# A graph network kernel: the last stage's weights split inside layer 3, and layer 3's rows not stored

## The chip, the cores and the metric

The kernel runs on one core of one Trainium2 chip. The metric is the device time of one execution in microseconds (us). The engines are PE (TensorE, matmuls), PEld (its weight loads), DVE (VectorE), ACT (ScalarE), POOL (GpSimd) and SP (SyncE, which here only issues DMAs and waits). SPq stands for SP's own instruction queue.

## The reference

`x` has 10000 rows of 1024 float32 values; `src` and `dst` are 12500 edges. An attention block comes first, whose result is added to `x` and normalised to give a row that is kept as `x1b`. Then comes a residual network on 256 wide rows `h`, three times

```
agg = segment_sum(h[src], dst)
z   = relu((h + agg) @ Wa + ba) @ Wb + bb
h   = h + relu(layernorm(z, ng, nb))
```

and at the end

```
delta = relu(h @ Wd1 + bd1) @ Wd2 + bd2       # Wd1: 256x512, Wd2: 512x1024
y     = layernorm(x + delta, out_g, out_b)
out   = layernorm(x + y)
```

All of it is float32. A matmul of float32 in the fast format is made of three products: each operand is taken apart in a high part (a cast to fp32r) and a low part (the value less the high part), and hi*hi, hi*lo and lo*hi are summed.

## The kernel before

The program is a row of stages. Each stage is a block with a program per engine, and ends with barriers of all engines that also clear its semaphores; the waits that an engine has at its end are waits before those barriers. The stages are: placing the edges, the attention's inputs, scores and sums, the network's inputs (`network_inputs`), then for each of three layers a sum over neighbours (`add_neighbours`, L1519) and the layer itself (`layer`, L1643), and last `network_outputs` (L1867). The rows are padded to 10240: 20 groups of 512, each of four tiles of 128.

**The rows.** `env.rows` holds all 10240 rows of the network in SBUF. A neighbour sum adds the gathered rows to it, and a layer reads it by transposing (L1729) and writes the new rows into it (L1861). Since the next neighbour sum gathers from HBM, SP also stores each group to `h_rows` (L1696), and at the layer's end waits for all 20 stores (L1699). After layer 3 nothing reads `h_rows` any more, but the store is made for all three layers.

**A layer.** Work goes by group, in steps g = 0 to 19 and two more. In step g PE makes the first product of group g + 1 (L1710, `first`), transposes group g + 2 (`turn`), and makes the second product of group g, a tile at a time, into two PSUM banks in turn (L1721, `second`). ACT splits off the high parts (L1766, L1767), copies the transposes (L1760) and squares the tiles (L1787). DVE, in order within step g: the gain of group g - 1 (L1842, L1844), the low part of group g + 1 in two halves (`rest_a`, L1814), the four bias additions `plus` (L1835), which free the PSUM banks, and the row write of group g - 2 (L1861). POOL adds a bias to the four tiles that the gain has left (L1800). SP loads each group's old rows four groups ahead (L1693). On SP, DVE and ACT the steps are a hardware loop over four at a time between written-out ends (`run`, L103); PE's steps are all written out.

**The last stage.** Its weights Wd1 and Wd2 are needed as high and low parts, 1024 (Wd1) and 4096 (Wd2) elements a partition each. SP issues six loads (L1940 to L1946): Wd1 into the buffers of the x1b tiles, Wd2 into those of the results, the column bd1, and bd2, out_g and out_b each broadcast to all partitions. DVE, ACT and POOL all wait for the six (`weights_in`). DVE then takes the two weights apart (L2095 to L2099, semaphore `split`), while ACT copies the high part of the transposed rows (`part_h`, L2038) and POOL makes a bias (L1971). The low part of the transposed rows is DVE's (`rest_h`, L2105) and comes behind the weights on its queue. There is one PSUM buffer for the transposes, so PE can transpose group 1 only when `rest_h` of group 0 has read it (L2003 to L2011). SP loads the first x1b tile only when the weights have been taken apart, as it lies where Wd1 had lain (L1946, L1954).

After that the stage goes by tile: PE makes one quarter of the product with Wd1 for the next group (`first`, into `d_ps`, L1990) and the product with Wd2 of this tile (`second`, into `delta_ps`, L1999), both through the helper at L1925. ACT and DVE take the first product apart (L2044, L2045, L2109), DVE adds x1b (L2128) and makes the two layer norms with ACT, POOL makes `x1o` from the x1b tile and the bias (L1980), and SP loads x1b tiles two ahead (L1954) and stores results (L1959).

Of the kernel before, what the change touches and what calls it, by code (L numbers as in the profile page):

```python
# [1615 lines left out]

def layer_weights(nc, ctx, number):

    w = Env()

    def sb(name, shape):
        return ctx.enter_context(nc.sbuf_tensor(f"weights{number}_{name}", shape, F32))

    w.wa = sb("wa", [P, KH, HID])
    w.wb = sb("wb", [P, KH, HID])
    w.ba_col = sb("ba_col", [P, KH])
    w.bb_b = sb("bb_b", [P, HID])
    w.ng_b = sb("ng_b", [P, HID])
    w.nb_b = sb("nb_b", [P, HID])
    return w  # L1630
# [11 lines left out]

def layer(nc, env, number, weights, h_dram):  # L1643


    with ExitStack() as ctx:
        stage = Stage(nc, ctx, f"layer{number}")
        sb, ps, sem, done = stage.sb, stage.ps, stage.sem, stage.done
        R = 4
        wa, wb_whole, ba_col, bb_b, ng_b, nb_b = weights.wa, weights.wb, weights.ba_col, weights.bb_b, weights.ng_b, weights.nb_b  # L1650
        wb = [sb(f"wb_{n}", [P, KH, HID], F32R) for n in ("hi", "lo")]
# [4 lines left out]
        z = sb("z", [P, R, SUB, HID])  # L1656
        unread = sb("unread4", [P, SUB, HID])
        square = sb("square4", [P, 2, SUB])
# [4 lines left out]

        split = sem("split4")
        h_in = [sem(f"h4_in{u}") for u in range(R)]
        h_out = sem("h4_out")
# [15 lines left out]
        SPLITS = 8  # L1682

        @block.sync
        def _(sp):
            def rows(g):
                return h_dram[bass.ds(g * GROUP, GROUP), :].rearrange("(s p) d -> p s d", p=P)

            def step(g, u, q):
                if inside(g, T):  # L1690
                    if inside(g - R, T):
                        sp.wait_ge(h_done.sem, h_done.after(g - R))
                    sp.dma_start(h_row[:, u], rows(g)).then_inc(h_in[u], 16)  # L1693
                if inside(g - 3, T):
                    sp.wait_ge(h_done.sem, h_done.after(g - 3))
                    sp.dma_start(rows(g - 3), env.rows[:, bass.ds((g - 3) * SUB, SUB), :]).then_inc(h_out, 16)  # L1696

            run(sp, T, R, 3, step)
            sp.wait_ge(h_out, GROUPS * 16)  # L1699

# [105 lines left out]
        def _(dve):  # L1806
# [22 lines left out]
            for m in range(KH):  # L1829
                rest_a(0, 0, m)  # L1830

            def plus(g, u, s):
                t = g * SUB + s
                dve.wait_ge(z_done.sem, z_done.after(t))
                v.tensor_tensor(z[:, u, s, :], z_ps[s % 2][:, 0:HID], bb_b[:], ALU.add).then_inc(zb_done.sem, 1)  # L1835

            def step(g, u, q):
# [19 lines left out]
                if inside(g - 2, T):  # L1857
                    k, w = g - 2, (u - 2) % R
                    dve.wait_ge(affine_done.sem, affine_done.after(k))
                    dve.wait_ge(h_in[w], (q if u >= 2 else q - 1) * 16 + 16)  # L1860
                    v.scalar_tensor_tensor(env.rows[:, bass.ds(k * SUB, SUB), :], z[:, w], 0.0, h_row[:, w], ALU.max,  # L1861
                                           ALU.add).then_inc(h_done.sem, 1)

            run(dve, T, R, 2, step, last=R)


def network_outputs(nc, env, Wd1, bd1, Wd2, bd2, out_g, out_b, x1b_dram, out):  # L1867


    with ExitStack() as ctx:  # L1870
# [3 lines left out]
        RB = 2  # L1874
        wd1 = [sb(f"wd1_{n}", [P, KH, MID], F32R) for n in ("hi", "lo")]
        wd2 = [sb(f"wd2_{n}", [P, KM, D], F32R) for n in ("hi", "lo")]
        hT = [sb(f"hT_{n}", [P, 2, 2, KH, PAIR], F32R) for n in ("hi", "lo")]
        dT = [sb(f"dT_{n}", [P, 2, KM, GROUP], F32R) for n in ("hi", "lo")]
        bd1_col = sb("bd1_col", [P, KM])
        g_b = sb("g_b", [P, D])  # L1880
# [13 lines left out]
        weights_in = sem("weights_in5")  # L1894
        split = sem("split5")
        bias_done = sem("bias_done5")
# [20 lines left out]
        U = 2 * SUB  # L1917
        LOADS = 6 * 16
        WHOLE = 4

# [17 lines left out]
        def _(sp):  # L1938

            sp.dma_start(x1b[:].rearrange("p s d -> p (s d)")[:, 0:KH * MID], Wd1.rearrange("(k p) n -> p k n", p=P)).then_inc(weights_in, 16)  # L1940
            sp.dma_start(x1o[:], Wd2.rearrange("(k p) n -> p k n", p=P)).then_inc(weights_in, 16)
            with nc.allow_non_contiguous_dma("a column of weights"):
                sp.dma_start(bd1_col[:], bd1.rearrange("(k p) -> p k", p=P)).then_inc(weights_in, 16)
            for to, of in ((x1b[:, 1, :], bd2), (g_b[:], out_g), (bb_b[:], out_b)):
                sp.dma_start(to, of.partition_broadcast(P)).then_inc(weights_in, 16)  # L1945
            sp.wait_ge(split, WHOLE)  # L1946
            sp.wait_ge(bias_done, 1)

# [19 lines left out]
        @block.gpsimd  # L1968
        def _(pool):
            pool.wait_ge(weights_in, LOADS)  # L1970
            nc.gpsimd.tensor_tensor(bb_b[:], bb_b[:], x1b[:, 1, :], ALU.subtract).then_inc(bias_done, 1)  # L1971
            pool.wait_ge(bias_done, 1)
            pool.wait_ge(split, WHOLE)

            def step(t, u, q):
                r = u % RO
                pool.wait_ge(x1b_in[r], turns(u, q) * 16 + 16)
                if not isinstance(t, int) or t >= RO:
                    pool.wait_ge(out_done[r], turns(u, q) * 16)
                nc.gpsimd.tensor_tensor(x1o[:, r, :], x1b[:, u % RB, :], bb_b[:], ALU.add).then_inc(x1o_done.sem, 1)  # L1980

            run(pool, T, U, 0, step)

        @block.tensor
        def _(pe):
# [28 lines left out]
            turn(1)  # L2014
            pe.wait_ge(split, WHOLE)
            for m in range(KM):
# [15 lines left out]
        def _(act):  # L2032
# [29 lines left out]

            act.wait_ge(weights_in, LOADS)
            part_h(0, 0)
# [24 lines left out]
        def _(dve):  # L2089
            v = nc.vector  # L2090
            w_done.open(dve)
            d_lo.open(dve)
            dve.wait_ge(weights_in, LOADS)

            parts = ((wd1, x1b[:].rearrange("p s (k n) -> p (s k) n", n=MID)[:, 0:KH, :]), (wd2, x1o[:]))  # L2095
            for i, (w, whole) in enumerate(parts):
                v.tensor_copy(w[0][:], whole).then_inc(split, 1)  # L2097
                dve.wait_ge(split, 2 * i + 1)
                v.tensor_tensor(w[1][:], whole, w[0][:].bitcast(F32), ALU.subtract).then_inc(split, 1)  # L2099
            inner = Chain(stage, dve, "inner_chain", 2)  # L2100
# [57 lines left out]
def build(nc, x, src, dst, L0_gnn_rms_w, L0_gnn_W_down, L0_gnn_Wl, L0_gnn_Wr, L0_gnn_att, L0_gnn_W_up, L1_gnn_ln_in_g,  # L2158
# [12 lines left out]
    with ExitStack() as ctx:  # L2171
        env = consts(nc, ctx)
        with ExitStack() as tables:
# [12 lines left out]
            for i in range(LAYERS):  # L2186
                with ExitStack() as held:
                    weights = layer_weights(nc, held, i)
                    rows = (L1_gnn_layer_Wa[i], L1_gnn_layer_Wb[i], L1_gnn_layer_ba[i], L1_gnn_layer_bb[i], L1_gnn_layer_ng[i],
                            L1_gnn_layer_nb[i])  # L2190
                    add_neighbours(nc, env, i, h, weights, rows)
                    layer(nc, env, i, weights, h)
            network_outputs(nc, env, L1_gnn_Wd1, L1_gnn_bd1, L1_gnn_Wd2, L1_gnn_bd2, L1_gnn_out_g, L1_gnn_out_b, x1b, out)

# [24 lines left out]
```

## Time and profile before

| what | value |
|---|---|
| median of 3 runs | 3558.21 us (3555.6 to 3561.41) |
| the profiled execution | 3560.74 us |
| its span in the profile | 3559.0 us |
| PE busy over the span | 2906.3 us (82%) |
| DVE, ACT, POOL busy | 2133.7, 1752.3, 1460.0 us |
| granted TensorE clock, mean | 0.925 of full speed |
| moved by DMA | 438.68 MB |
| layer 3, first row load to last row write | 2786.96 to 2950.62 us |
| last stage, from its first instruction | 2954.47 us |

The span is what the profiler saw of one execution; 1.7 us of the execution's time lie outside it. Times in the views are microseconds from the start of the span. A row of a timeline gives the start, the time it covers (for several merged instructions from the first start to the last end), the engine, the line and operation, what is written and read, the number of instructions, and in brackets the engine's idle time before them with what ended it. A granted clock (PEclk) of 1.00 is 2.4 GHz and 0.50 is 1.2 GHz.

### The profile page before, as it was taken

Reading aid. Unit: us, or ns where it says so; the run is one execution under the profiler, and the core shown is the slowest. Engines: PE = TensorE matmul, PEld = TensorE weight load, DVE = VectorE, ACT = ScalarE, POOL = GpSimd, SP = SyncE. Lnnn points to the kernel's source line nnn. Section 1 sums busy time; section 2 is a strip of 40 time slices with the busy share of each in tenths; the row PEclk is TensorE's granted clock in tenths of the full one; section 3 lists DMA queues with packets and bytes.
Section 4 is the critical chain, followed back from the end, with each engine's and each line's share of the span. In section 5 each row is a group of like instructions: output and inputs, shape, how many; then the busy total and the mean of one; then the engine's idle time right before and its main releaser. Section 6 shows DMA issues by size and latency. Waiting matters only on the chain. (4 is left out here: it accounts for less than half of the span.)

```text
span 3559.0 us, 58437 instructions
## 1 busy us (share of the span) xinstructions
PE 2906.3 (82%) x17260; PEld 2426.5 (68%) x17260; DVE 2133.7 (60%) x3866; ACT 1752.3 (49%) x3559; POOL 1460.0 (41%) x1529
## 2 busy tenths in 40 slices
PE   0899982336573999999999978976987895999998
PEld 0799971224353899999999955745655674888887
DVE  7566666778452555555556423742662475777777
ACT  0556640012151444444444445744755673777777
POOL 0677407770181222222222274356347332333332
PEclk9999995557696999999999999999999997999999
DMA  0555534341563333333333232443343343444443
GB/s 7 162 157 157 152 122 136 116 115 42 158 184 108 116 118 118 118 118 119 120 118 118 83 107 88 142 123 102 112 141 106 97 142 118 148 153 149 149 153 137
DMA packets 245997, 438.68 MB, mean 123 GB/s; under 512 B 36572, under 2 KB 165382, under 8 KB 245846
## 3 DMA queue, kind: packets, MB, share of 16 engines
q1 hardware_dynamic: 158966, 288.02, 25.2%
q0 software_dynamic: 29920, 64.64, 6.8%
q10 hardware_dynamic: 56960, 84.07, 6.5%
q8 instruction: 86, 1.41, 0.2%
q14 instruction: 65, 0.53, 0.1%
HBM read 279.34 MB, written 157.06 MB: 123 GB/s over the span
## 5 line engine op out<-in xcount | busy, mean ns | idle before, releaser
L1218 POOL TENSOR_TENSOR mid_x_buf<-mid_x_buf,mid_bd_b 128x256 f32<-128x256 f32 x320 | 238.3, 782 | 655.3 <-ACT mid_xn L1345 655.3
L1980 POOL TENSOR_TENSOR post_x1o<-post_x1b,post_bb_b 128x1024 f32<-128x1024 f32 x80 | 192.4, 2405 | 379.2 <-DMA post_x1b<-x1b_rows 379.2
L1583 PE MATMUL sum_bank<-sum_h_src,sum_sel_l 128*128 x1056 | 265.0, 395 | 94.2 <-SPq L1552 61.4
L1563 POOL DMA_INDIRECT sum_h_src<-h_rows,packed x294 | 283.9, 966 | 89.5 <-issue 83.5
L1800 POOL TENSOR_TENSOR layer_z<-layer_z,weights_nb_b 128x256 f32<-128x256 f32 x240 | 171.7, 748 | 340.0 <-DVE layer_z L1844 340.0
L1583 PEld LDWEIGHTS sum_bank<-sum_h_src,sum_sel_l 128*128 128x128 f32 x1056 | 191.3, 191 | 169.2 <-issue 147.7
L1612 DVE TENSOR_TENSOR sum_sel_l<-iota_row,pointers 128x512 f32<-128x512 f32 x132 | 91.0, 693 | 287.5 <-PE sum_bank L1583 276.3
L1474 DVE TENSOR_TENSOR mid_hidT_lo<-mid_hid,mid_hidT_hi 128x256 fp32r<-128x256 f32 x160 | 89.2, 557 | 246.3 <-ACT mid_hidT_hi L1360 246.3
L1710 PE MATMUL layer_a_ps<-layer_zT,weights_wa 128*128 128x512 f32 x480 | 218.3, 598 | 1.3 <-DVE layer_aT_lo L1814 1.3
L577 DVE TENSOR_TENSOR pre_xT_lo<-pre_xT_ps,pre_xT_hi 128x1024 fp32r<-128x1024 f32 x80 | 98.0, 1224 | 162.6 <-ACT pre_xT_hi L512 162.6
L1163 PE MATMUL mid_w_ps<-mid_xnT_hi,mid_w_hi 128*128 128x256 f32 x1280 | 182.6, 285 | 1.3 <-DVE mid_xnT_lo L1438 0.9
L1163 PE MATMUL mid_w_ps<-mid_xnT_hi,mid_w_lo 128*128 128x256 f32 x1280 | 179.8, 283 | 0.0
L1163 PE MATMUL mid_w_ps<-mid_xnT_lo,mid_w_hi 128*128 128x256 f32 x1280 | 179.7, 283 | 0.0
L1601 ACT ACTIVATE rows<-sum_bank 128x256 f32<-128x256 f32 x237 | 91.0, 384 | 172.7 <-PE sum_bank L1583 171.9
L1925 PE MATMUL post_delta_ps<-post_wd_hi,post_dT_hi 128*128 128x512 f32 x640 | 171.6, 390 | 0.9 <-DVE post_x1o L2148 0.9
L633 POOL DMA_INDIRECT packed_slots<-pre_moves_sb x100 | 121.7, 1217 | 121.8 <-DMA pre_moves_sb<-moves 91.6
L1925 PE MATMUL post_delta_ps<-post_wd_hi,post_dT_lo 128*128 128x512 f32 x640 | 171.2, 389 | 0.0
L1925 PE MATMUL post_delta_ps<-post_wd_lo,post_dT_hi 128*128 128x512 f32 x640 | 171.1, 389 | 0.0
L756 PE MATMUL scores_scoreT_ps<-scores_identb,scores_parts 128*12 128x128 bf16 x100 | 14.8, 303 | 186.6 <-DVEq L864 186.6
L1163 PEld LDWEIGHTS mid_w_ps<-mid_xnT_hi,mid_w_hi 128*128 128x128 f32 x1280 | 164.3, 191 | 2.0 <-DVE mid_xnT_lo L1438 1.4
L1163 PEld LDWEIGHTS mid_w_ps<-mid_xnT_hi,mid_w_lo 128*128 128x128 f32 x1280 | 165.1, 192 | 0.0
L1163 PEld LDWEIGHTS mid_w_ps<-mid_xnT_lo,mid_w_hi 128*128 128x128 f32 x1280 | 165.0, 192 | 0.0
(276 smaller groups left out, 8068.4 us busy)
## 6 DMA issues: line engine op xcount, KB each, us to landing
x1b_rows<-mid_x_buf ACTq DMA_DIRECT2D x80, 512.0 KB, 3.4
post_x1b<-x1b_rows SPq DMA_DIRECT2D x80, 512.0 KB, 3.4
pre_x_buf<-in_x_dram SPq DMA_DIRECT2D x79, 512.0 KB, 3.7
mid_x_buf<-in_x_dram SPq DMA_DIRECT2D x79, 512.0 KB, 3.9
out_dram<-post_x1o SPq DMA_DIRECT2D x78, 512.0 KB, 2.6
layer_h_row<-h_rows SPq DMA_DIRECT2D x60, 512.0 KB, 4.4
h_rows<-rows SPq DMA_DIRECT2D x60, 512.0 KB
scores_prow<-pair_pointers SPq DMA_DIRECT2D x44, 256.0 KB, 3.3
```

The source lines that it names most:

```text
L577: v.tensor_tensor(xT[1][:, u, :, j * P:(j + 1) * P], xT_ps[j][:], xT[0][:, u, :, j * P:(j + 1) * P].bitcast(F32), ALU.subtract).then_inc(x ...
L633: pool.indirect_dma_start(out=table, out_offset=bass.IndirectOffsetOnAxis(ap=moves[:, i, row:row + 1], axis=0), in_=moves[:, i, a:b], in_o ...
L1163: mm = nc.tensor.matmul(out, lhs(a, k), rhs(b, k), start=(a == b == 0 and k == 0), stop=(a == 1 and k == n_k - 1))
L1218: ins = nc.gpsimd.tensor_tensor(x_buf[:, s, n:n + HID], x_buf[:, s, n:n + HID], bd2_b[:, n:n + HID], ALU.add)
L1563: pool.indirect_dma_start(out=h_src[:, i, :], out_offset=None, in_=h_dram, in_offset=bass.IndirectOffsetOnAxis(ap=env.packed[:, i, 0:1], a ...
L1583: nc.tensor.matmul(bank[:, bass.ds(tile & (BANKS - 1), 1), 0:HID], sel[:, k // QUAD % R, u, :], h_src[:, bass.ds(item, 1), :], start=False ...
L1601: nc.scalar.activation(env.rows[:, j, :], bank[:, j % BANKS, 0:HID], ACT.Copy).then_inc(evacuated.sem, 1)
L1612: nc.vector.tensor_tensor(sel[:, b % R], env.iota_row[:, 0:P].unsqueeze(1).broadcast_to([P, QUAD, P]), pointers[:, b * QUAD:(b + 1) * QUAD ...
L1710: mm = nc.tensor.matmul(a_ps[m][:], wa[:, k, m * P:(m + 1) * P], zT[:, u % 2, k, :], start=(k == 0), stop=(k == KH - 1))
L1800: ins = nc.gpsimd.tensor_tensor(z[:, u, s, :], z[:, u, s, :], nb_b[:], ALU.add)
L1925: mm = nc.tensor.matmul(out, lhs(a, k), rhs(b, k), start=(a == b == 0 and k == 0), stop=(a == 1 and k == n_k - 1))
L1980: nc.gpsimd.tensor_tensor(x1o[:, r, :], x1b[:, u % RB, :], bb_b[:], ALU.add).then_inc(x1o_done.sem, 1)
```

## The change

1. The split weights of the last stage and the column bd1 become tensors of their own (`output_weights`), allocated at layer 3 in the place where the last stage had them. So that they can lie there, layer 3's own weights go to the other side of SBUF.
2. In layer 3 SP loads the raw weights in five pieces of 128x1024 (512 KB each): Wd1 is piece 0, and a block of 128 rows of Wd2 each of pieces 1 to 4. They go through three buffers (`raw`). Pieces 0 to 2 and the column are issued at SP's step 1, pieces 3 and 4 at step 8.
3. DVE takes one piece apart at the end of each of its steps 3, 5, 7, 9 and 11, with a cast and a subtraction as before.
4. In layer 3 the new rows are no longer stored to `h_rows`, and SP waits at its end for the column alone.
5. SP's and DVE's programs of layer 3 are written out step by step, where layers 1 and 2 keep the loop.
6. The last stage has three loads left (bd2, out_b, out_g), and only POOL waits for them. bd2 lands in the last result buffer. The waits of ACT, DVE, PE, POOL and SP for weights, for their splitting and (SP) for POOL's bias are gone.
7. In all three layers the unread output of the squares is bf16 instead of float32, and each has five semaphores more.

```diff
-def layer_weights(nc, ctx, number):
+def layer_weights(nc, ctx, number, side):
...
-        return ctx.enter_context(nc.sbuf_tensor(f"weights{number}_{name}", shape, F32))
+        return ctx.enter_context(nc.sbuf_tensor(f"weights{number}_{name}", shape, F32, side=side))
...
+def output_weights(nc, ctx):
+
+    w = Env()
+
+    def sb(name, shape, dt=F32):
+        return ctx.enter_context(nc.sbuf_tensor(f"outputs_{name}", shape, dt))
+
+    w.wd1 = [sb(f"wd1_{n}", [P, KH, MID], F32R) for n in ("hi", "lo")]
+    w.wd2 = [sb(f"wd2_{n}", [P, KM, D], F32R) for n in ("hi", "lo")]
+    w.bd1_col = sb("bd1_col", [P, 16])[:, 0:KM]
+    return w
...
+def layer(nc, env, number, weights, h_dram, outputs=None, output_rows=None):
...
+        RAW = 3
+        APART = (3, 5, 7, 9, 11)
...
-        unread = sb("unread4", [P, SUB, HID])
+        raw = sb("raw", [P, RAW, KH * MID]) if outputs else None
+        unread = sb("unread4", [P, SUB, HID], BF16)
...
+        raw_in = [sem(f"raw_in{i}") for i in range(RAW)]
+        column_in = sem("column_in")
+        raw_apart = sem("raw_apart")
...
+        def piece(i):
+
+            if i == 0:
+                return [w[:].rearrange("p k n -> p (k n)") for w in outputs.wd1]
+            return [w[:, i - 1, :] for w in outputs.wd2]
+
         @block.sync
         def _(sp):
+            def fetch(i):
+                if i >= RAW:
+                    sp.wait_ge(raw_apart, 2 * (i - RAW) + 2)
+                if i == 0:
+                    sp.dma_start(raw[:, 0, :].rearrange("p (k n) -> p k n", n=MID), output_rows[0].rearrange("(k p) n -> p k n", p=P)).then_inc(raw_in[0], 16)
+                else:
+                    sp.dma_start(raw[:, i % RAW, :], output_rows[1][(i - 1) * P:i * P, :]).then_inc(raw_in[i % RAW], 16)
...
-                if inside(g - 3, T):
+                if outputs and g == 1:
+                    for i in range(RAW):
+                        fetch(i)
+                    with nc.allow_non_contiguous_dma("a column of weights"):
+                        sp.dma_start(outputs.bd1_col, output_rows[2].rearrange("(k p) -> p k", p=P)).then_inc(column_in, 16)
+                if outputs and g == 8:
+                    for i in range(RAW, 1 + KM):
+                        fetch(i)
+                if not outputs and inside(g - 3, T):
                     sp.wait_ge(h_done.sem, h_done.after(g - 3))
                     sp.dma_start(rows(g - 3), env.rows[:, bass.ds((g - 3) * SUB, SUB), :]).then_inc(h_out, 16)
 
-            run(sp, T, R, 3, step)
-            sp.wait_ge(h_out, GROUPS * 16)
+            if outputs:
+                for g in range(T + 3):
+                    step(g, g % R, g // R)
+                sp.wait_ge(column_in, 16)
+            else:
+                run(sp, T, R, 3, step)
+                sp.wait_ge(h_out, GROUPS * 16)
...
+            def take_apart(i):
+                hi, lo = piece(i)
+                dve.wait_ge(raw_in[i % RAW], i // RAW * 16 + 16)
+                v.tensor_copy(hi, raw[:, i % RAW, :]).then_inc(raw_apart, 1)
+                dve.wait_ge(raw_apart, 2 * i + 1)
+                v.tensor_tensor(lo, raw[:, i % RAW, :], hi.bitcast(F32), ALU.subtract).then_inc(raw_apart, 1)
...
-
-            run(dve, T, R, 2, step, last=R)
...
+                if outputs and g in APART:
+                    take_apart(APART.index(g))
+
+            if outputs:
+                for g in range(T + 2):
+                    step(g, g % R, g // R)
+            else:
+                run(dve, T, R, 2, step, last=R)
...
+def network_outputs(nc, env, weights, bd2, out_g, out_b, x1b_dram, out):
...
-        wd1 = [sb(f"wd1_{n}", [P, KH, MID], F32R) for n in ("hi", "lo")]
-        wd2 = [sb(f"wd2_{n}", [P, KM, D], F32R) for n in ("hi", "lo")]
+        wd1, wd2, bd1_col = weights.wd1, weights.wd2, weights.bd1_col
...
-        bd1_col = sb("bd1_col", [P, KM])
...
-        LOADS = 6 * 16
-        WHOLE = 4
+        LOADS = 3 * 16
...
-            sp.dma_start(x1b[:].rearrange("p s d -> p (s d)")[:, 0:KH * MID], Wd1.rearrange("(k p) n -> p k n", p=P)).then_inc(weights_in, 16)
-            sp.dma_start(x1o[:], Wd2.rearrange("(k p) n -> p k n", p=P)).then_inc(weights_in, 16)
-            with nc.allow_non_contiguous_dma("a column of weights"):
-                sp.dma_start(bd1_col[:], bd1.rearrange("(k p) -> p k", p=P)).then_inc(weights_in, 16)
-            for to, of in ((x1b[:, 1, :], bd2), (g_b[:], out_g), (bb_b[:], out_b)):
+            for to, of in ((x1o[:, RO - 1, :], bd2), (bb_b[:], out_b), (g_b[:], out_g)):
                 sp.dma_start(to, of.partition_broadcast(P)).then_inc(weights_in, 16)
-            sp.wait_ge(split, WHOLE)
-            sp.wait_ge(bias_done, 1)
...
-            nc.gpsimd.tensor_tensor(bb_b[:], bb_b[:], x1b[:, 1, :], ALU.subtract).then_inc(bias_done, 1)
+            nc.gpsimd.tensor_tensor(bb_b[:], bb_b[:], x1o[:, RO - 1, :], ALU.subtract).then_inc(bias_done, 1)
             pool.wait_ge(bias_done, 1)
-            pool.wait_ge(split, WHOLE)
...
-            pe.wait_ge(split, WHOLE)
...
-            act.wait_ge(weights_in, LOADS)
...
-            dve.wait_ge(weights_in, LOADS)
-
-            parts = ((wd1, x1b[:].rearrange("p s (k n) -> p (s k) n", n=MID)[:, 0:KH, :]), (wd2, x1o[:]))
-            for i, (w, whole) in enumerate(parts):
-                v.tensor_copy(w[0][:], whole).then_inc(split, 1)
-                dve.wait_ge(split, 2 * i + 1)
-                v.tensor_tensor(w[1][:], whole, w[0][:].bitcast(F32), ALU.subtract).then_inc(split, 1)
...
-                    weights = layer_weights(nc, held, i)
+                    weights = layer_weights(nc, held, i, "left" if i < LAYERS - 1 else "right")
...
-                    layer(nc, env, i, weights, h)
-            network_outputs(nc, env, L1_gnn_Wd1, L1_gnn_bd1, L1_gnn_Wd2, L1_gnn_bd2, L1_gnn_out_g, L1_gnn_out_b, x1b, out)
+                    if i == LAYERS - 1:
+                        outputs = output_weights(nc, tables)
+                        layer(nc, env, i, weights, h, outputs, (L1_gnn_Wd1, L1_gnn_Wd2, L1_gnn_bd1))
+                    else:
+                        layer(nc, env, i, weights, h)
+            network_outputs(nc, env, outputs, L1_gnn_bd2, L1_gnn_out_g, L1_gnn_out_b, x1b, out)
```

## Rows read from the trace of the kernel before

**Rows 1.** Busy time by stretch; columns as its first line says
```profile
core 0: us, PE busy (x) PEld busy (x) DVE busy (x) ACT busy (x) POOL busy (x), PEclk, DMA share, GB/s
...
2951.00:2999.00 48.00, 19.57 (x79) 15.62 (x80) 15.70 (x10) 8.25 (x12) 7.57 (x3) 0.63 0.33 121
3000.00:3556.00 556.00, 547.29 (x2478) 453.10 (x2476) 434.58 (x892) 432.84 (x726) 187.67 (x78) 1.00 0.41 148
2957.00:2960.00 3.00, 0.00 (x0) 0.00 (x0) 0.00 (x0) 0.00 (x0) 0.00 (x0) 0.50 0.99 381
...
2800.00:2936.00 136.00, 135.81 (x734) 97.19 (x733) 102.22 (x218) 104.12 (x276) 50.77 (x72) 1.00 0.40 124
```

**Rows 2.** Timeline at the boundary: start us, us, engine, line, operation, idle before
```profile
2949.39 1.23 DVE L1861 SCALAR_TENSOR_TENSOR rows<-layer_z,layer_h_row 128x1024 f32<-128x1024 f32 x1 [2.65 <-POOL layer_z L1800]
2954.47 0.37 SPq L1940 DMA_DIRECT2D post_x1b<-in_L_gnn_Wd_dram  x1
...
2954.51 1.94 PE L2008 MATMUL post_hT_ps<-ident,rows 128*128 128x128 f32 x8 [12.61 <-PEq L162]
...
2969.08 1.03 ACT L2038 ACTIVATE post_hT_hi<-post_hT_ps 128x1024 fp32r<-128x1024 f32 x1 [25.84 <-DMA post_bb_b<-in_L_gnn_out_b_dram]
2969.08 0.69 DVE L2097 CAST post_wd_hi<-post_x1b 128x1024 fp32r<-128x1024 f32 x1 [18.47 <-DMA post_bb_b<-in_L_gnn_out_b_dram]
2969.12 2.85 POOL L1971 TENSOR_TENSOR post_bb_b<-post_bb_b,post_x1b 128x1024 f32<-128x1024 f32 x1 [19.77 <-DMA post_bb_b<-in_L_gnn_out_b_dram]
2969.81 3.25 DVE L2099 TENSOR_TENSOR post_wd_lo<-post_x1b,post_wd_hi 128x1024 fp32r<-128x1024 f32 x1
...
2975.29 4.43 DVE L2099 TENSOR_TENSOR post_wd_lo<-post_x1o,post_wd_hi 128x4096 fp32r<-128x4096 f32 x1
2979.63 1.22 DVE L2105 TENSOR_TENSOR post_hT_lo<-post_hT_ps,post_hT_hi 128x1024 fp32r<-128x1024 f32 x1
...
2980.91 1.97 PE L2008 MATMUL post_hT_ps<-ident,rows 128*128 128x128 f32 x8 [24.45 <-DVE post_hT_lo L2105]
...
2993.36 1.15 PE L1925 MATMUL post_delta_ps<-post_wd_hi,post_dT_hi 128*128 128x512 f32 x4
...
2999.08 1.23 DVE L2128 SCALAR_TENSOR_TENSOR post_delta_ps<-post_delta_ps,post_x1b 128x1024 f32<-128x1024 f32 x1 [5.82 <-PE post_delta_ps L1925]
```

**Rows 3.** Waits of SP between layer 3 and the last stage
```profile
SPq L1646 <- DMA h_rows<-rows: 2.5, 1, 2.5
```

**Rows 4.** Timeline, from the third neighbour sum to layer 3
```profile
2782.99 0.39 ACT L1601 ACTIVATE rows<-sum_bank 128x256 f32<-128x256 f32 x1
2786.96 0.93 SPq L1693 DMA_DIRECT2D layer_h_row<-h_rows  x2
```

**Rows 5.** Timeline of DVE, one step of layer 3
```profile
2840.70 1.21 DVE L1861 SCALAR_TENSOR_TENSOR rows<-layer_z,layer_h_row 128x1024 f32 x1
...
2845.38 0.42 DVE L1835 TENSOR_TENSOR layer_z<-layer_z_ps,weights_bb_b 128x256 f32<-128x256 f32 x1 [1.07 <-PE layer_z_ps L1721]
...
2848.14 1.22 DVE L1861 SCALAR_TENSOR_TENSOR rows<-layer_z,layer_h_row 128x1024 f32 x1
```

**Rows 6.** Timeline of PE, the same step of layer 3
```profile
2845.88 0.48 PE L1721 MATMUL layer_z_ps<-layer_wb_hi,layer_aT_hi 128*128 128x256 f32 x2
```

**Rows 7.** Timeline of POOL around the same step
```profile
2836.36 2.81 POOL L1800 TENSOR_TENSOR layer_z<-layer_z,weights_nb_b 128x256 f32<-128x256 f32 x4 [4.65 <-DVE layer_z L1844]
2843.79 2.83 POOL L1800 TENSOR_TENSOR layer_z<-layer_z,weights_nb_b 128x256 f32<-128x256 f32 x4 [4.62 <-DVE layer_z L1844]
```

**Rows 8.** The chain that ended last: start us, us, what
```profile
2982.88 4.68 PE post_d_ps L1925 x12
...
3005.84 1.36 PE post_d_ps L1925 x6
```

**Rows 9.** Busy time by stretch, single microseconds (columns as in rows 1)
```profile
2945.00:2946.00 1.00, 0.00 (x0) 0.00 (x0) 1.00 (x3) 0.00 (x0) 0.32 (x1) 0.95 0.98 347
2986.00:2987.00 1.00, 1.00 (x4) 0.75 (x3) 0.25 (x1) 0.71 (x2) 1.00 (x1) 0.57 0.00 0
```

More of the change, by code:

```diff
@@ L1640, in load_weights @@
         sp.dma_start(to[:], of.partition_broadcast(P)).then_inc(weights_in, 16)
-def layer(nc, env, number, weights, h_dram):
+def output_weights(nc, ctx):
[7 more added lines that the diff above has]
+def layer(nc, env, number, weights, h_dram, outputs=None, output_rows=None):
     with ExitStack() as ctx:
@@ L1862, in step @@
                                            ALU.add).then_inc(h_done.sem, 1)
-            run(dve, T, R, 2, step, last=R)
-def network_outputs(nc, env, Wd1, bd1, Wd2, bd2, out_g, out_b, x1b_dram, out):
+                if outputs and g in APART:
[6 more added lines that the diff above has]
+def network_outputs(nc, env, weights, bd2, out_g, out_b, x1b_dram, out):
     with ExitStack() as ctx:
@@ L1894, in network_outputs @@
         weights_in = sem("weights_in5")
-        split = sem("split5")
         bias_done = sem("bias_done5")
```

## The prediction, before the changed kernel was run

> **What bounds the kernel now.** I read the busy time by stretch first. The last stage's steady part is TensorE's: PE is busy for 547.29 of 556 us, at a granted clock of 1.00 [rows 1]. So is the middle of layer 3: 135.81 of 136 us, with DVE at 102.22 and POOL at 50.77. Between them, from 2951 to 2999, PE works for 19.57 of 48 us and the clock is 0.63. Whatever this change gives must come from that hole; whatever it costs will be in a layer 3 in which PE has no idle time to give.
>
> The timeline of the hole [rows 2] reads in five pieces. DVE writes the last rows at 2949.39 + 1.23 = 2950.62. The last stage begins at 2954.47. ACT, which has had its transposes since 2954.51 + 1.94 = 2956.45, starts only at 2969.08, because it waits for all six loads. DVE then takes the weights apart until 2979.63 and only then makes the first low half of the transposed rows. From there PE runs on: second transposes at 2980.91, first product with Wd2 at 2993.36, and DVE's first read of a finished tile at 2999.08.
>
> **What is removed at the boundary.** Layer 3 no longer stores its rows, so SP has no landing to wait for at its end. That wait is 2.5 us [rows 3]. Before it stands one issue, about 0.4 us (two issues take 0.93 [rows 4]), which goes too: 2.9 us. What stays is 3.85 - 2.9 = 0.95 us of hand-shakes, so the last stage should begin at 2950.62 + 0.95 = 2951.57 on the old scale. The bounds: the gap from the sum to layer 3, where no store lands, is 2786.96 - (2782.99 + 0.39) = 3.58 us [rows 4]; if the real floor were that, the gain would be 0.27. I take 2.9, since SP's own wait is seen here and 3.58 belongs to another stage's end; 0.27 to 2.9 is kept for the range.
>
> **What is removed inside the last stage.** Before, the first low half (rest_h) starts 2979.63 - 2954.47 = 25.16 us after the stage's start. Afterwards nothing but its own inputs holds it: transposes 1.98, ACT's copy 1.03, and two hand-overs of 0.06 (PE starts at 2980.91 after DVE's end at 2979.63 + 1.22 = 2980.85): 3.13 us. This saves 25.16 - 3.13 = 22.03. All later steps, from PE's second transposes on, keep their distances. The sum at the boundary is 22.03 + 2.9 = 24.9 us, and since the rest of the stage is bound by PE, it moves forward whole.
>
> Is something else late next? SP now issues three broadcasts and then the x1b tiles. 512 KB each makes 1.5 MB and 0.5 MB for tile 0; at the 381 GB/s seen in the old load [rows 1] that is about 5.4 us plus issues and landing, so some 10 us after the start. DVE wants tile 0 at 3.13 + (2999.08 - 2979.63) = 22.6 us. POOL's bias (2.85 us [rows 2]) and its first x1o (less than that again) end near 16. All are hidden, with 6 to 12 us of cover; if the cover were gone, each microsecond of lateness would cost one. The column bd1 is loaded in layer 3 now, and ACT's wait for it goes.
>
> TensorE's clock may move the result a little. It is at half until late in 2986 [rows 9], 6 us after the second transposes. In the new start PE works for 2 us, pauses for about 2.4 and works again, so it may rise earlier or as before. At most, with the clock full from the start, the second transposes (1.97) would save about 1 and the first twelve products (4.68) would take 2 x 1.36 = 2.72 [rows 8]: 2.9 us. The nearest row is the old rise, so I take 0 and keep 2.9 for the range.
>
> **What is added in layer 3.** Five pieces of 128x1024 are taken apart on DVE, behind the row write of steps 3, 5, 7, 9 and 11. One piece is a cast, 0.69, a hand-over until the subtraction starts 0.04, and a subtraction. For the last, two rows: 3.25 us for 1024 elements, and 4.43 for 4096, that is 1.11 per 1024 [rows 2]. The first ran while POOL did its 2.85 us on SBUF, the second with POOL idle. I take 1.13; a piece is then 0.69 + 0.04 + 1.13 = 1.86 us.
>
> What slack has DVE? A step is 2848.14 - 2840.70 = 7.44 us [rows 5]. From the row write to the next plus DVE has no pause; before that plus it idles 1.07 us for PE [rows 5]. The plus ends at 2845.38 + 0.42 = 2845.80, and PE starts the product that needs its bank at 2845.88 [rows 6]: there is no further slack. So 1.86 - 1.07 = 0.79 us reaches PE, plus 0.06 of hand-over that had been hidden: 0.85 per piece, and 5 x 0.85 = 4.3 us in all. PE has no idle time in layer 3 [rows 1], so none is won back. Behind the piece on DVE's queue stand the gains (L1844), for which POOL waits, and the first rest_a, for which PE waits only a step's end later; both have more room than the plus.
>
> The bounds of the five pieces: 0, if DVE's idle elsewhere in the step or a step shortened by its constants in place of registers (the loop is written out) takes them up; and 5 x (0.69 + 0.04 + 3.25 - 1.07 + 0.06) = 14.9, if each subtraction meets POOL. POOL's work stands at 2836.36 + 2.81 = 2839.17 and then from 2843.79 [rows 7]. A piece would stand from 2841.91 to 2843.77, and POOL's next work waits for gains that are queued behind it. So the nearer row is the one without POOL.
>
> The Trainium skill, in "SBUF — State Buffer", section "SBUF: two separate sides", says that DVE and GpSimd share one pair of ports, that a DVE operation with two SBUF inputs or in a two-port mode takes it exclusively against GpSimd, and that the loser stands still for the whole instruction. This trace agrees: the 3.25 us subtraction is 1.13 us of work after POOL's end at 2969.12 + 2.85 = 2971.97. By that rule alone the pieces would cost 14.9 if they met POOL, and 4.3 if they don't.
>
> **Edits that I cost at nothing.** Three pieces and the column are issued at SP's step 1, two more at step 8. These are six issues of about 0.46 [rows 4] ahead of row loads that are read two steps (15 us) later, and the 20 stores of 512 KB that go leave more room in the queue than 5 loads take; without this cover a late row load would hold DVE's row write. The bf16 scratch of the squares changes a write only. The five more semaphores and the side of the weights change no instruction's work, and the longer DVE and SP programs stand beside PE's, which is already written out. For all of these I keep +/- 1 us.
>
> **The sum.** 24.9 - 4.3 = 20.6 us. The profiled execution took 3560.74 us for a span of 3559.0; it would take 3540.1. The median of the runs shown, 3558.21, is 2.5 lower, and becomes 3537.6.
>
> **The rivals.**
> 1. The pieces are hidden: gain 24.9, time 3533.3. For it: DVE idles 1.07 and then 0.5 more per step. Against: the 0.5 comes behind the plus that PE needs. The early clock (gain up to 23.5, time 3534.7) lies beside it.
> 2. The subtractions meet POOL: cost 14.9, gain 10.0, time 3548.2. For it: the row of 3.25. Against: POOL's times in rows 7.
> 3. The boundary keeps 3.58 us of hand-shakes: gain 20.6 - 2.6 = 18.0, time 3540.2. Against: SP's own wait in rows 3.
> 4. The change doesn't do what it says: the start is held by the broadcasts or the first x1b tile instead of the weights. From 22.6 us after the start it decides; at a load as slow as the old one (2969.08 - 2954.47 = 14.6 us for 4 MB) it still would not. If it did, some 3 to 10 us would go: about 3544.
> 5. Slower than before: the pauses that the pieces put into PE let its clock fall to 1.2 GHz in layer 3, from step 3 to step 11. Twelve products take 4.68 at half and 2.72 at full clock [rows 8], a factor of 1.72, so a step of 7.44 becomes 12.8, 5.4 more. It decides from 20.6 / 5.4 = 3.8 such steps; nine cost 48, time 3586. For it: PE has full work now, and would have pauses. Against: PE stopped at 2954.51 - 12.61 = 2941.90 [rows 2], and the clock was still at 0.95 in the microsecond from 2945 [rows 9]; a pause here is 0.85. The Trainium skill, "TensorE: Matmul & The Clock Gate", section "Loop structure matters more than you think", warns that long waits between matmuls send TensorE back to its lower clock; what that would do here is this rival's sum, and the trace so far shows the fall only after a far longer pause.
>
> **How the numbers follow.** Forecast 0.70; pieces hidden or clock early 0.09; POOL met 0.07; long hand-shakes 0.08; loads late 0.03; clock lost 0.03. The range reaches down past rival 1 by the small unknowns and a difference between executions of 2.5 us, to 3530, and up past rivals 3 and 4 to 3547; rival 2 and rival 5, 0.10 together, are left out. 0.2% is 7.1 us, about what can be told from no change here. Slower by more than that is rival 5, 0.03. Within it needs a cost near 14 us beyond the forecast: 0.02. Faster: 0.95.
>
> **What would show it.** Right: the last stage's first transposes about 1 us after layer 3's last row write; ACT's first copy 2 us behind them; the first Wd2 product about 17 us after the stage's start; steps 3, 5, 7, 9 and 11 of layer 3 longer by 0.8 to 0.9 us and the others still 7.44; subtractions of 1.1 us. Wrong: subtractions near 3 us (rival 2), no longer steps (rival 1), a clock under 1.00 between steps 3 and 11 (rival 5), or DVE's first read in the last stage waiting for a load and not for PE (rival 4).

## The result

The changed kernel takes 3550.52 us (median of 16 runs, 3547.85 to 3554.42) where the kernel before takes 3559.4 (16 runs, 3555.6 to 3562.73). The ratio is 0.9977, 95% interval 0.997 to 0.9985: faster by 8.9 us, or 0.23%. The forecast was 20.6 us faster, 3537.6, with a range of 3530 to 3547. The direction was right; the size was off by more than a factor of two, and the time lies outside the range.

The profiled execution took 3548.93 us for a span of 3546.1. I compare its parts with the parts of the profile before. First the timeline at the boundary and the waits of SP; they answer to [rows 2] and [rows 3].

```profile
2949.03 1.23 DVE L1914 SCALAR_TENSOR_TENSOR rows<-layer_z,layer_h_row 128x1024 f32<-128x1024 f32 x1 [2.65 <-POOL layer_z L1846]
2951.05 0.34 SPq L1996 DMA_DIRECT2D post_x1o<-in_L_gnn_bd_dram  x1
...
2951.09 1.94 PE L2056 MATMUL post_hT_ps<-ident,rows 128*128 128x128 f32 x8 [9.54 <-PEq L162]
...
2953.07 1.02 ACT L2085 ACTIVATE post_hT_hi<-post_hT_ps 128x1024 fp32r<-128x1024 f32 x1 [10.18 <-PE post_hT_ps L2056]
2954.13 1.23 DVE L2144 TENSOR_TENSOR post_hT_lo<-post_hT_ps,post_hT_hi 128x1024 fp32r<-128x1024 f32 x1 [3.87 <-ACT post_hT_hi L2085]
...
2955.41 1.97 PE L2056 MATMUL post_hT_ps<-ident,rows 128*128 128x128 f32 x8 [2.37 <-DVE post_hT_lo L2144]
...
2966.78 1.09 PE L1980 MATMUL post_delta_ps<-outputs_wd_hi,post_dT_hi 128*128 128x512 f32 x4
...
2972.58 1.23 DVE L2167 SCALAR_TENSOR_TENSOR post_delta_ps<-post_delta_ps,post_x1b 128x1024 f32<-128x1024 f32 x1 [6.00 <-PE post_delta_ps L1980]
```

The last row write ends at 2949.03 + 1.23 = 2950.26, and the stage begins 0.79 us later; before it was 3.85. The first product with Wd2 comes 2966.78 - 2951.05 = 15.73 us after the stage's start; before, 38.89. So the boundary gave 3.06 + 23.16 = 26.2 us, where 24.9 were forecast. DVE's first read waits for PE and not for a load. TensorE's clock rose late in 2958, about 3.4 us after the start of the second transposes; before it was late in 2986 [rows 9], 6 us after them. The busy time by stretch, whose third number from the end is the granted clock:

```profile
2957.00:2958.00 1.00, 1.00 (x4) 0.83 (x3) 0.00 (x0) 0.59 (x1) 0.00 (x0) 0.50 0.99 385
2958.00:2959.00 1.00, 1.00 (x4) 0.80 (x3) 0.53 (x1) 0.43 (x1) 0.13 (x1) 0.59 1.03 418
```

Layer 3 took more, as expected. The timeline of DVE in step 3 answers to [rows 5]:

```profile
2821.98 1.22 DVE L1914 SCALAR_TENSOR_TENSOR rows<-layer_z,layer_h_row 128x1024 f32<-128x1024 f32 x1
2823.11 0.69 DVE L1881 CAST outputs_wd_hi<-layer_raw 128x1024 fp32r<-128x1024 f32 x1
2823.84 1.23 DVE L1883 TENSOR_TENSOR outputs_wd_lo<-layer_raw,outputs_wd_hi 128x1024 fp32r<-128x1024 f32 x1
2824.98 0.17 DVE L1895 RECIPROCAL layer_rstd<-layer_rstd 128x4 f32<-128x4 f32 x1
...
2827.37 0.42 DVE L1888 TENSOR_TENSOR layer_z<-layer_z_ps,weights_bb_b 128x256 f32<-128x256 f32 x1
...
2830.13 1.22 DVE L1914 SCALAR_TENSOR_TENSOR rows<-layer_z,layer_h_row 128x1024 f32<-128x1024 f32 x1
...
2837.57 1.22 DVE L1914 SCALAR_TENSOR_TENSOR rows<-layer_z,layer_h_row 128x1024 f32<-128x1024 f32 x1
```

The step is 2830.13 - 2821.98 = 8.15 us in place of 7.44, and the next one, which has no piece, is 7.44 again. The plus that had waited 1.07 us for PE has no idle time ahead of it now. The subtraction took 1.23 and met no work of POOL, whose instructions around it are these:

```profile
2817.64 2.81 POOL L1846 TENSOR_TENSOR layer_z<-layer_z,weights_nb_b 128x256 f32<-128x256 f32 x4 [4.76 <-DVE layer_z L1897]
2826.94 2.81 POOL L1846 TENSOR_TENSOR layer_z<-layer_z,weights_nb_b 128x256 f32<-128x256 f32 x4 [6.48 <-DVE layer_z L1897]
```

Five such steps cost 3.5 us. The layer from its first row load to the last row write took 2950.26 - 2783.47 = 166.79 us, 3.1 more than before, since its start up to the first row write was 0.3 us shorter in this execution.

Up to here the profile is better than the forecast. The loss is in the part that the forecast had called untouched. The chain that ended last, in the middle of the last stage and at its end:

```profile
3195.20 0.87 PE post_hT_ps L2056 x8
...
3203.05 1.39 PE post_d_ps L1980 x6
3204.44 5.60 PE post_delta_ps L1980 x24
...
3224.01 0.87 PE post_hT_ps L2056 x8
...
3505.68 5.61 PE post_delta_ps L1980 x24
...
3543.95 1.24 ACT post_x1o L2125
```

And the same view of the kernel before:

```profile
3188.04 0.87 PE post_hT_ps L2008 x8
...
3202.53 1.36 PE post_d_ps L1925 x6
3203.89 5.44 PE post_delta_ps L1925 x24
...
3216.14 0.87 PE post_hT_ps L2008 x8
...
3518.89 5.45 PE post_delta_ps L1925 x24
...
3556.80 1.24 ACT post_x1o L2079
```

The 24 products of a tile with Wd2 (`post_delta_ps`) take 5.60 us, before 5.44. The six with Wd1 take 1.39, before 1.36; the transposes take 0.87 in both. The granted clock is 1.00 in both. From one group's transposes to the next, which is four tiles, it is 28.81 us against 28.10, so a tile has grown by 0.18. PE sets this pace until the chain leaves it near the end, after 5.61 from 3505.68 (before: 5.45 from 3518.89). From the first product with Wd2 up to there it is 544.5 us against 531.0. What follows, the layer norms of the last tiles on ACT and DVE, is 33.9 us against 33.7 and has hardly grown. Together it is 578.4 us against 564.7: 13.7 us lost. The profile's sum: 26.2 - 3.1 - 13.7 = 9.4 us, near the 8.9 of the medians. (The rest of the 12.9 us between the two spans lies ahead of layer 3, which began 3.5 us earlier in this execution.)

A matmul of the stage by itself, minimum, median and maximum in ns, after and then before:

```profile
L1980 PE MATMUL post_delta_ps<-outputs_wd_hi,post_dT_hi x640: 392/394/504, 2966.8 to 3533.2; 128*128 128x512 f32 x160
...
L1980 PE MATMUL post_delta_ps<-outputs_wd_lo,post_dT_hi x640: 393/394/399, 2967.7 to 3534.1; 128*128 128x512 f32 x160
```

```profile
L1925 PE MATMUL post_delta_ps<-post_wd_hi,post_dT_hi x640: 389/389/504, 2993.4 to 3546.0; 128*128 128x512 f32 x160
...
L1925 PE MATMUL post_delta_ps<-post_wd_lo,post_dT_hi x640: 387/389/398, 2994.3 to 3546.9; 128*128 128x512 f32 x160
```

The medians are 5 ns longer, and the chain above shows no wait between these matmuls. Neither order nor shape nor count of these matmuls had changed.

### The profile page after: what moved, and what is told of

Same layout as the page of the kernel before. It is cut to its first block and busy times, and to the rows that moved or that the text cites. A ratio compares the mean times of both kernels' runs of the same rounds, so it can differ in the third digit from the quotient of the medians.

```text
span 3546.1 us, 58230 instructions
## 1 busy us (share of the span) xinstructions
PE 2923.8 (82%) x17260; PEld 2431.4 (69%) x17260; DVE 2133.2 (60%) x3872; ACT 1751.8 (49%) x3559; POOL 1457.2 (41%) x1529
## 3 DMA queue, kind: packets, MB, share of 16 engines
q8 instruction: 85, 1.39, 0.2%
## 5 line engine op out<-in xcount | busy, mean ns | idle before, releaser
L1980 PE MATMUL post_delta_ps<-outputs_wd_hi,post_dT_hi 128*128 128x512 f32 x640 | 175.7, 396 | 0.9 <-DVE post_x1o L2187 0.9
L1980 PE MATMUL post_delta_ps<-outputs_wd_lo,post_dT_hi 128*128 128x512 f32 x640 | 175.3, 396 | 0.0
L1980 PE MATMUL post_delta_ps<-outputs_wd_hi,post_dT_lo 128*128 128x512 f32 x640 | 175.2, 395 | 0.0
```

Source lines behind the costliest of these rows:

```text
L1980: mm = nc.tensor.matmul(out, lhs(a, k), rhs(b, k), start=(a == b == 0 and k == 0), stop=(a == 1 and k == n_k - 1))
```

## The experiments

What else had changed in the stage? Item 1 of the change says that the weights lie where they lay. That is so for wd1 and wd2. But the column bd1, now 64 bytes a partition, lies directly behind them, and so hT and dT, the transposed operands, lie 64 bytes higher than before; the tensors behind them (g_b, bb_b, x1b, x1o) lie 32 bytes higher, since the column's old place of 32 bytes is gone there. No view shows addresses; all of these follow from the order and the sizes of the allocations, the column's 16 bytes taken as rounded up to 32. Three theories: A, the place of hT and dT; B, the place of the tensors behind; C, something else in the new order, such as the earlier start or the loads.

**e1: the changed kernel with the old addresses.** The column goes to the other end of SBUF, and its old room stays empty.

```diff
-    w.bd1_col = sb("bd1_col", [P, 16])[:, 0:KM]
...
+            column = tables.enter_context(nc.sbuf_tensor("outputs_bd1_col", [P, KM], F32, side="right"))
...
         dT = [sb(f"dT_{n}", [P, 2, KM, GROUP], F32R) for n in ("hi", "lo")]
+        sb("place", [P, KM])
         g_b = sb("g_b", [P, D])
```

> The changed kernel, with one difference: the column bd1 (64 bytes a partition, which the change put ahead of hT and dT) lies at the other end of SBUF, so hT, dT and all later tensors of the last stage have the addresses of the kernel before. Theory A (the addresses of the transposed operands hT and dT): the 24 products of a tile take 5.44 us again and not 5.60, a matmul 389 ns and not 394; 80 tiles give back 12.8 us, some 3537 to 3538 us. Theory B (the addresses of the tensors behind them, g_b, bb_b, x1b, x1o): the same here. Theory C (nothing of addresses: the earlier start, the missing stores or the other order of loads slows TensorE): 394 ns stays, 3550 us.

Measured: 3537.83 us against 3559.75, ratio 0.9943 (0.9926 to 0.9959), 21.9 us faster than before. Its chain:

```profile
3199.99 5.44 PE post_delta_ps L1980 x24
3205.43 1.36 PE post_d_ps L1980 x6
...
3219.04 0.87 PE post_hT_ps L2056 x8
```

5.44 and 1.36 are back. Theory C has fallen: nothing but addresses differs from the changed kernel.

**e2 to e4: the kernel before, with unused bytes.** Nothing of the change is in these. Each of the three runs has one of the lines with a plus sign.

```diff
+        sb("place", [P, 16])      # e2: ahead of hT, so hT, dT and all behind move by 64 bytes
         hT = [sb(f"hT_{n}", [P, 2, 2, KH, PAIR], F32R) for n in ("hi", "lo")]
+        sb("place", [P, 16])      # e4: dT and all behind move by 64 bytes
         dT = [sb(f"dT_{n}", [P, 2, KM, GROUP], F32R) for n in ("hi", "lo")]
         bd1_col = sb("bd1_col", [P, KM])
+        sb("place", [P, 8])       # e3: only what lies behind moves, by 32 bytes
         g_b = sb("g_b", [P, D])
```

> The kernel before, with 64 unused bytes a partition ahead of hT: hT, dT and all behind them move up by 64 bytes, nothing else changes. The later tensors keep their remainder by 64. Theory A: a matmul with Wd2 goes from 389 to 394 ns, the 24 products of a tile from 5.44 to 5.60, the kernel becomes slower by some 13 us, 3572. Theory B (the later tensors' alignment by 64): 389 ns, no change. Theory C: no change.

> The kernel before, with 32 unused bytes a partition behind the column bd1: g_b, bb_b, x1b, x1o and the later tensors get exactly the addresses that they have in the changed kernel, hT and dT keep theirs. Theory A: 389 ns, 5.44 us a tile, no change. Theory B: 394 ns, 5.60 us a tile, slower by 13 us. Theory C: no change.

> The kernel before, with 64 unused bytes a partition between hT and dT: dT, which holds the stationary operand of the products with Wd2, moves by 64 bytes, and hT, the moving operand of the products with Wd1, stays. If theory A is about each operand's own place: the products with Wd2 go to 5.60 us a tile as in the changed kernel, the six products with Wd1 stay at 1.36, and the kernel is slower by 12 to 13 us. If only hT's place matters: no change. Theories B (alignment by 64) and C: no change.

Measured: e2 3571.59 us, ratio 1.0038 (1.0025 to 1.005); e3 3558.81, ratio 0.9997 (0.9987 to 1.0007); e4 3572.0, ratio 1.0038 (1.0024 to 1.0052), all against 3559.75. The chains of e2, e3 and e4:

```profile
3203.08 1.39 PE post_d_ps L1926 x6
3204.47 5.60 PE post_delta_ps L1926 x24
```

```profile
3202.63 1.36 PE post_d_ps L1926 x6
3203.99 5.44 PE post_delta_ps L1926 x24
```

```profile
3205.15 1.39 PE post_d_ps L1926 x6
3206.53 5.60 PE post_delta_ps L1926 x24
```

64 unused bytes alone make the old kernel 12 us slower, with the same 5.60 as in the changed kernel, and the shift of dT without hT is enough for it. Theory A stands; B has fallen at the shift of 32 bytes that e3 made. One expectation missed: in e4 the products with Wd1 also went to 1.39, though their own operands, wd1 and hT, had not moved. They stand between products with Wd2 on PE's queue; what passes the delay on to them was not tested.

**e5 to e7 and e10 to e12: dT's own place or its distance?** e5 puts the 64 bytes ahead of wd1, so that all four tensors move together. The others put 32, 128, 256 or 1024 bytes between hT and dT. e12 lays wd1_lo (4096 bytes) behind wd2 instead of ahead of it.

```diff
+        sb("place", [P, 16])      # e5
         wd1 = [sb(f"wd1_{n}", [P, KH, MID], F32R) for n in ("hi", "lo")]
...
         hT = [sb(f"hT_{n}", [P, 2, 2, KH, PAIR], F32R) for n in ("hi", "lo")]
+        sb("place", [P, n])       # e7: n = 8, e6: 32, e10: 64, e11: 256
         dT = [sb(f"dT_{n}", [P, 2, KM, GROUP], F32R) for n in ("hi", "lo")]
```

```diff
-        wd1 = [sb(f"wd1_{n}", [P, KH, MID], F32R) for n in ("hi", "lo")]
+        wd1 = [sb("wd1_hi", [P, KH, MID], F32R)]                             # e12
         wd2 = [sb(f"wd2_{n}", [P, KM, D], F32R) for n in ("hi", "lo")]
+        wd1.append(sb("wd1_lo", [P, KH, MID], F32R))
```

> The kernel before, with 64 unused bytes a partition ahead of wd1, so wd1, wd2, hT and dT all move up by 64 bytes and keep their distances. Theory R (what counts is where dT, the stationary operand, stands to wd2, the moving one): the 24 products of a tile stay at 5.44 us, no change of the time. Theory S (what counts is dT's own place): 5.60 us as in the run that moved dT alone by 64, slower by 12 to 13 us.

> The kernel before, with 128 unused bytes a partition between hT and dT. If the effect of a shift repeats with 128 bytes: 5.44 us a tile, no change. If it repeats with a longer step, or any shift costs: 5.60 us or another value than 5.44, slower.

> The kernel before, with 32 unused bytes a partition between hT and dT: half the shift that cost 12 us. If the effect goes by blocks of 64 bytes: 5.44 us a tile or, if a load of weights then touches one block more, over 5.44. If it grows with the shift: near 5.52, slower by 6 us.

> The kernel before with dT moved by 256 bytes against wd2. If the distance counts by its remainder by 256: the 24 products of a tile take 5.44 us. If by a larger block: 5.6.

> The kernel before with dT moved by 1024 bytes against wd2. By the remainder by 1024 or less: 5.44 us for 24 products. By a larger block: 5.6.

> The kernel before with wd1_lo laid behind wd2 and not ahead of it: wd2 moves down by 4096 bytes, hT, dT and all behind stay. The distance from wd2 to dT grows by 4096. If it counts by its remainder by 4096 or less: 5.44 us for 24 products. If the whole 16384 counts (wd2 hi and lo and dT hi and lo lay at multiples of it from each other): 5.6. If dT's own place counted and not the distance, as the run that moved all speaks against: 5.44.

Measured, with the pieces of the chain for 24 and 6 products. The distance from wd2_hi to dT_hi was 2 x 16384 (wd2) + 2 x 8192 (hT) = 49152 bytes, a multiple of 16384, and the table gives what was added to it:

| kernel | dT itself moved by | distance to wd2 grew by | 24 products, us | 6 products, us |
|---|---|---|---|---|
| before, e1, e3 | 0 | 0 | 5.44 | 1.36 |
| e7 | 32 | 32 | 5.59 | 1.37 |
| the change, e2, e4 | 64 | 64 | 5.60 | 1.39 |
| e6 | 128 | 128 | 5.59 | 1.38 |
| e10 | 256 | 256 | 5.44 | 1.36 |
| e11 | 1024 | 1024 | 5.44 | 1.36 |
| e5 | 64 | 0 | 5.44 | 1.36 |
| e12 | 0 | 4096 | 5.44 | 1.36 |

The chains of e5, e6, e7, e10, e11 and e12, a line of each:

```profile
3204.89 5.44 PE post_delta_ps L1926 x24
```

```profile
3204.91 5.59 PE post_delta_ps L1926 x24
```

```profile
3205.11 5.59 PE post_delta_ps L1926 x24
```

```profile
3204.37 5.44 PE post_delta_ps L1926 x24
```

```profile
3200.24 5.44 PE post_delta_ps L1926 x24
```

```profile
3203.05 5.44 PE post_delta_ps L1926 x24
```

The times go with them: e5 3557.46 us, ratio 1.0001 (0.9991 to 1.0011); e6 3569.41, ratio 1.0037 (1.0024 to 1.0051); e7 3570.12, ratio 1.0035 (1.002 to 1.0051), all against 3558.23. e10, e11 and e12 have a single run each, and only their profiles are used. So dT's own place doesn't matter, and its distance to the weights does: additions of 0, 256, 1024 and 4096 bytes, all multiples of 256, give the fast spacing, and 32, 64 and 128 the slow one. Other remainders were not run. The loss does not grow with the shift: 32 bytes cost as much as 64.

It is e5 that parts distance from place, as dT moved by 64 bytes there too and nothing was lost. e12 doesn't part them, since dT stayed where it was and the distance grew by a multiple of 256. e5 also settles theory B for a shift of 64 bytes: the tensors behind dT lie there as in e4, and only e4 is slow. Since hT moved with dT in e2 and the time was still lost, the distance to hT is not it. One thing is argued and not shown: wd1 and wd2 moved together in every run but e12, and there apart by multiples of 4096 bytes, so no run tells the distance to wd2 from that to wd1. That the 24 products read dT and wd2 alone speaks for wd2.

**e9: the store alone.** The kernel before, where layer 3 neither stores its rows nor waits for it.

```diff
-                if inside(g - 3, T):
+                if number < LAYERS - 1 and inside(g - 3, T):
...
-            sp.wait_ge(h_out, GROUPS * 16)
+            if number < LAYERS - 1:
+                sp.wait_ge(h_out, GROUPS * 16)
```

> The kernel before, in which layer 3 alone doesn't store its rows and SP does not wait for stores at its end; the output stays the same, since nothing reads them. The boundary term of the forecast alone: the last stage starts 0.8 to 0.95 us after the last row write in place of 3.85, 2.9 us are won. Rival (a floor of 3.58 us of hand-shakes as between sum and layer): 0.3 us.

Measured: 3554.76 us against 3558.8, ratio 0.9989 (0.9979 to 0.9999). The timeline:

```profile
2954.52 1.23 DVE L1862 SCALAR_TENSOR_TENSOR rows<-layer_z,layer_h_row 128x1024 f32<-128x1024 f32 x1 [2.65 <-POOL layer_z L1801]
2956.53 0.38 SPq L1941 DMA_DIRECT2D post_x1b<-in_L_gnn_Wd_dram  x1
```

From 2955.75 to 2956.53 is 0.78 us: the boundary shrank by 3.07 us. The medians are 4.0 us apart, with an interval of 0.4 to 7.5, which agrees with that. The floor of 3.58 us is no floor of this boundary.

**e8: the pieces in halves.** e1, with each piece taken apart in two halves of 128x512, one at the end of each of DVE's steps 3 to 12. SP's wait before it loads into a raw buffer again counts the halves.

```diff
-        APART = (3, 5, 7, 9, 11)
+        APART = range(3, 13)
...
-            def take_apart(i):
-                hi, lo = piece(i)
+            def take_apart(j):
+                i, c = j // 2, bass.ds(j % 2 * 512, 512)
+                hi, lo = [w[:, c] for w in piece(i)]
...
-                v.tensor_copy(hi, raw[:, i % RAW, :]).then_inc(raw_apart, 1)
+                v.tensor_copy(hi, raw[:, i % RAW, c]).then_inc(raw_apart, 1)
...
```

> The changed kernel with the last stage at the old addresses, and with each piece taken apart in two halves of 128x512, one at the end of each of DVE's steps 3 to 12. Slack theory: a half costs 0.43 + 0.04 + 0.69 = 1.16 us less about 0.1 by which its neighbours overlap, the slack of a step is 1.06, so the ten steps stay at 7.44 us (7.55 at most) in place of five of 8.15; 2.5 to 3.5 us are won back from 3537.8: 3534.3 to 3535.3. Rival (the steps were longer for another reason than DVE's work, such as the loads of the pieces, or PE does not pass on what DVE wins): five to ten steps stay longer and the time is 3537.8 or above.

Measured: 3532.3 us against 3558.23, ratio 0.9929 (0.9913 to 0.9946). Instructions that made a half, in ns, and two row writes around a step with one:

```profile
L1881 DVE CAST outputs_wd_hi<-layer_raw x10: 420/420/420, 2824.0 to 2890.9; 128x512 fp32r<-128x512 f32 x10
L1883 DVE TENSOR_TENSOR outputs_wd_lo<-layer_raw,outputs_wd_hi x10: 691/691/691, 2824.4 to 2891.3; 128x512 fp32r<-128x512 f32 x10
```

```profile
2822.84 1.22 DVE L1914 SCALAR_TENSOR_TENSOR rows<-layer_z,layer_h_row 128x1024 f32<-128x1024 f32 x1
...
2830.27 1.22 DVE L1914 SCALAR_TENSOR_TENSOR rows<-layer_z,layer_h_row 128x1024 f32<-128x1024 f32 x1
```

The step between these two row writes is 2830.27 - 2822.84 = 7.43 us, with a half in it, and the other steps with a half are 7.43 to 7.44 as well. The 3.5 us of the five long steps are gone, and the kernel is 25.9 us faster than before, the fastest of this study. DVE's slack in a step, 1.06 us, holds a half and not a whole piece. The time is below the 3534.3 to 3535.3 that were expected: against the kernel before in the same runs the halves gave 4.0 us more than e1 did, where 2.5 to 3.5 were expected. The intervals of the two ratios are too wide to tell these apart; the step times carry the reading.

## Why the prediction was wrong

The step that failed is in "What is removed inside the last stage": "All later steps, from PE's second transposes on, keep their distances", and with it "since the rest of the stage is bound by PE, it moves forward whole". The rest of the stage didn't move whole; each tile grew by 0.18 us as long as PE set the pace, 0.16 of it in the products with Wd2, because dT had moved by 64 bytes against wd2. The edit that did this, the column of `[P, 16]` between the weights and hT, stands in the diff, and the prediction didn't list it among its edits, not even at no cost. "The side of the weights" fell under the +/- 1 us that was kept for all small edits, but no address was worked out. The term was 13.7 us in the profile, two thirds of the gain that was forecast.

e1 is the forecast's own kernel, the change without that shift: 3537.83 us, where 3537.6 was forecast. The nearness of the two times is partly luck. In the same runs the kernel before took 3559.75, so the measured gain is 21.9 us (15 to 26 by the interval of the ratio), where 20.6 were forecast, and the terms below were each off towards a smaller gain, by 0.2, 1.2 and 0.8 us.

- The boundary: 2.9 us forecast, 3.06 in the profile, 3.07 in e9. Right, and rival 3 has fallen.
- The start of the last stage: 22.0 forecast, 23.2 measured. Up to the first `rest_h` the gain was 22.1, as forecast. The other 1.1 came between there and the first product with Wd2. What was mis-sized is the clock, taken at 0 with up to 2.9 as a bound; it rose about 2.5 us earlier, counted from the second transposes, and half of that, an estimate of what 2.5 us at the full clock in place of half of it give, is near the 1.1.
- The pieces: 0.85 us each forecast, 0.71 measured. The subtraction was longer than assumed, 1.23 for 1.13, but the next instruction starts about 0.1 before it ends, and the hand-over of 0.06 did not come on top. The remaining 0.08 was not traced. (One reading of the forecast was slightly off: the 3.25 us subtraction ended 2973.06 - 2971.97 = 1.09 us after POOL, not 1.13.) The mechanism, DVE's slack of 1.07 and the rest passed on to PE, is what e8 shows.
- Rival 1 (pieces hidden) failed as told, but became true with halves. Rival 2 (POOL) failed: the five subtractions took 1.22 us each, as the first row below shows (minimum, median and maximum in ns). Rival 4 (late loads) failed: DVE's first read waited 6.00 us for PE. Rival 5 (the clock) failed: 1.00 from 2820 to 2900, with DVE's longer steps in it, as the second shows.

```profile
L1883 DVE TENSOR_TENSOR outputs_wd_lo<-layer_raw,outputs_wd_hi x5: 1224/1224/1225, 2823.8 to 2886.2; 128x1024 fp32r<-128x1024 f32 x5
```

```profile
2820.00:2900.00 80.00, 77.40 (x414) 54.66 (x413) 67.06 (x134) 58.86 (x156) 28.59 (x41) 1.00 0.25 80
```

No rival held what happened. All five asked what the instructions wait for; none asked whether the same instruction still takes the same time.

## What to carry to other kernels

Where a change allocates, moves or resizes a tensor, work out the addresses of everything behind it, and keep the distance between the stationary and the moving operand of each matmul on the critical path a multiple of 256 bytes: all runs here that kept it so were fast, and 64 bytes cost 12 us of 3559. After a change, look at the durations of the instructions that it does not touch before looking at waits. And when work is put on an engine that has a slack in every step, cut it to the slack: five pieces of 1.9 us cost 3.5 us, ten of 1.1 cost nothing.

## What the runs showed of the hardware

In this kernel TensorE's spacing depends on where its two operands lie to each other in SBUF. With float32r matmuls of 128x512 and a new load of 128 columns ahead of each, at a granted clock of 1.00, it is 5.44 / 24 = 227 ns at the four distances run that are multiples of 256 bytes, and 5.60 / 24 = 233 ns at remainders of 32, 64 and 128. What the mechanism is stays open; that the load of the next stationary operand and the stream of the moving one meet in a part of SBUF would fit, but it is argued and not shown. The Trainium skill, "TensorE: Matmul & The Clock Gate", section "Step-by-step: what each phase is for", says that PE reads its moving operand and its weights through two ports, so that loading the next tile's weights takes no bandwidth from the running matmul. If the two reads do meet, which no run here shows, these runs differ from that by 2.9% of the spacing; how such a stage is costed is decided by the measurement either way. Whether the distance from wd1 to hT matters in the same way was not run by itself: e2, which moved it by 64 bytes, has the same 1.39 us as e4, which did not, so here it added nothing.
